# The four 16-wide-head attentions of an eight-layer network rewritten: stacked contraction, scores made twice

**Trace summary.** One profiled execution on the slowest core, in us unless ns is written; L12 is line 12 of the kernel. 1 busy time (PEld: TensorE's weight loads), 2 busy tenths in 40 slices (PEclk: granted clock), 3 DMA queues, 4 the chain that ended last, 5 costly groups with the idle time before them and its releaser, 6 DMA issues. The chain is left out here.

```text
span 2328.5 us, 38160 instructions
## 1 busy us (share of the span) xinstructions
PE 1912.5 (82%) x12474; PEld 1471.5 (63%) x12474; DVE 1402.6 (60%) x2736; ACT 803.7 (35%) x2173; POOL 373.5 (16%) x338
## 2 busy tenths in 40 slices
PE   0599999994884828999699999996888496699987
PEld 0255655563663526777588888885777374488874
DVE  3466666655565256887667667667777223477772
ACT  1254444441442313434234333333334132143330
POOL 0000000000000114221123223222231102322310
PEclk9999999996896868999799999997989698699995
DMA  4000000004101120000111111102321601100000
GB/s 164 29 12 8 7 7 7 0 0 138 34 0 32 60 62 19 14 13 1 51 41 36 53 37 47 43 19 70 90 67 32 211 6 44 52 15 14 7 7 18
DMA packets 73645, 91.09 MB, mean 39 GB/s; under 512 B 12242, under 2 KB 61515, under 8 KB 73292
## 3 DMA queue, kind: packets, MB, share of 16 engines
q1 hardware_dynamic: 69644, 78.84, 11.0%
q0 software_dynamic: 3904, 11.01, 1.4%
HBM read 81.58 MB, written 8.26 MB: 39 GB/s over the span
## 5 line engine op out<-in xcount | busy, mean ns | idle before, releaser
L734 ACT ACTIVATE a_probs<-ps,a_nmax 112x375 f32<-112x375 f32 (+1 forms) x512 | 290.7, 571 | 373.0 <-DVE a_nmax L917 361.5
L902 DVE COPY a_probsT<-ps 125x336 f32<-125x336 f32 (+1 forms) x512 | 250.2, 500 | 128.4 <-PE ps L601 128.1
L601 PEld LDWEIGHTS ps<-ident,a_probs 112*125 112x125 f32 (+1 forms) x1536 | 230.0, 190 | 100.3 <-issue 77.1
L601 PE MATMUL ps<-ident,a_probs 112*125 112x112 f32 (+1 forms) x1536 | 256.0, 277 | 37.4 <-DVE a_probsT L902 37.0
L917 DVE TENSOR_REDUCE a_nmax<-ps 112x2 f32<-112x750 f32 (+1 forms) x256 | 239.2, 935 | 35.9 <-PE ps L642 15.4
L1267 PE MATMUL ps<-e_x_high,e_w_high 128*114 128x448 f32 (+1 forms) x432 | 160.9, 373 | 23.7 <-DVE e_down_low L1392 14.1
L638 PE MATMUL ps<-a_k_high,a_qm_high 128*112 128x376 f32 x384 | 163.5, 426 | 12.3 <-POOL a_k_low L514 9.8
L1269 PE MATMUL ps<-e_x_high,e_w_low 128*114 128x448 f32 (+1 forms) x432 | 159.5, 369 | 0.0
L1268 PE MATMUL ps<-e_x_low,e_w_high 128*114 128x448 f32 (+1 forms) x432 | 159.4, 369 | 0.0
L218 PE MATMUL ps<-ident,xn 112*128 112x112 f32 x144 | 29.2, 397 | 155.4 <-DVE xn L178 143.4
L503 POOL TENSOR_TENSOR a_qm_low<-a_q_low,a_mask 128x896 fp32r<-128x896 f32 x48 | 108.2, 2274 | 261.4 <-DVE a_q_low L885 261.4
(11 more groups left out here) (340 smaller groups left out, 4067.7 us busy)
## 6 DMA issues: line engine op xcount, KB each, us to landing
e_w_loaded<-in_L_ffn_W SPq DMA_DIRECT2D x36, 341.0 KB
e_up<-in_L_ffn_W SPq DMA_DIRECT2D x16, 512.0 KB, 7.4
e_down<-in_L_ffn_W SPq DMA_DIRECT2D x16, 512.0 KB, 9.1
a_cT<-in_ctxT SPq DMA_DIRECT2D x16, 375.0 KB, 3.0
e_down_loaded<-in_L_ffn_W SPq DMA_DIRECT2D x18, 228.0 KB
e_up<-in_L_ffn_w SPq DMA_DIRECT2D x8, 512.0 KB, 10.0
e_down<-in_L_ffn_w SPq DMA_DIRECT2D x8, 512.0 KB, 9.8
sorted_out<-e_rows POOLq DMA_DIRECT2D x28, 128.0 KB, 2.0
```

The source lines that it names most:

```text
L601: last = nc.tensor.transpose(ps[0:kt, PT_BANKS[k % PTS], t * TQ:(t + 1) * TQ], probs[:, k % 4, at:at + kt], ident[0:TQ, 0:TQ])
L734: nc.scalar.activation(probs[:, k % 4, :], ps[0:TQ, k % 4, 0:nk], ACT.Exp, bias=nmax[:, p, k:k + 1], accum_out=sums[:, p, k:k + 1]).then_i ...
L902: nc.vector.tensor_copy(probsT[0:rows, k % 8, :], ps[0:rows, PT_BANKS[k % PTS], 0:NT * TQ]).then_inc(pT_copied, 1)
```

**Timings so far.**

- median of 3: 2327.77 us (2325.82 to 2328.49)
- the profiled execution's own time: 2330.31 us, span 2328.5 us, mean granted clock 0.905
- PE / PEld busy: 1912.5 us (82%) / 1471.5 us (63%)
- DVE / ACT / POOL busy: 1402.6 us (60%) / 803.7 us (35%) / 373.5 us (16%)
- L601 PE transposes of the probabilities: x1536, 256.0 us busy, mean 277 ns
- L902 DVE copies of them: x512, 250.2 us busy, mean 500 ns
- L734 ACT exponentials: x512, 290.7 us busy, mean 571 ns
- L917 DVE maxima: x256, 239.2 us busy, mean 935 ns
- L638, L639, L640 PE score products: x384 each, 163.5, 131.8 and 131.3 us busy
- sorted_out<-e_rows, stores issued by POOL: x28, 128.0 KB each, 2.0 us from issue to landing

**Task.**

```python
def _mha(x, wi, bi, wo, bo):                      # "self"; the others differ in q, k, v and the scale
    qkv = x @ wi.T + bi
    q, k, v = jnp.split(qkv, 3, axis=-1)
    q, k, v = (heads(q), heads(k), heads(v))       # B, 16 heads, rows, 16
    scores = jnp.einsum('bhqd,bhkd->bhqk', q, k) / jnp.sqrt(jnp.asarray(hd, x.dtype))
    attn = jax.nn.softmax(scores, axis=-1)
    o = jnp.einsum('bhqk,bhkd->bhqd', attn, v)
    return o.transpose(0, 2, 1, 3).reshape(B, S, D) @ wo.T + bo
```

**Patch.** The four attentions get a function of their own, `heads_of_16`. The columns of q and k are reordered so that a transfer can lay a head's 16 rows at any partition. Each head gets 64 rows: three groups of 16 for the parts (queries high, high, low; keys high, low, high, so that one product has all three terms) and 16 rows of which two hold the negated maximum in two parts against ones (a third the key mask in rope). Two heads share 128 partitions. GpSimd issues the transfers that stack them, six for each batch's keys and for each half of the queries. The scores are made by query, two heads at a time, for the maximum alone; a small transpose turns the maxima and a transfer puts them into the query stack. Then the scores are made again by key (125 x 112, the maximum already taken off), the exponential writes the probabilities in the layout that the value product wants, and a row of ones in the values (17th column) gives the sums. Queries of all batches are projected ahead of the first batch. Scores of the next batch run during a batch. The weights of the sorted expert layers are loaded in those layers' own block, the second pass after the first up-projection.

```diff
+def heads_of_16(nc, core, tag, kind, A, x, gate, xn, xnT, before, out=None):
...
+    PAIRS, U, W = H // 2, 2, 4 * TQ
+    hd, wide = 16, 32
+    nk = TQ if self_ else CK
...
+    S_BANKS, ST_BANKS, PIECE_BANKS, OUT_BANK = (0, 1), (2, 3, 4), (5, 6), 7
+    KS = 1 if self_ else 3
+
+    scores_at = {k: [k] for k in range(8)} if raw else {k: [2 * k, 2 * k + 1] for k in range(4)}
+    rounds_at = {k: k for k in range(ROUNDS)} if NT == 3 else {0: 0, 3: 1}
+    where = {"linear": {0: ["k0"], 1: ["R"], 2: ["k1"], 3: ["m0", "O"], 4: ["v0"], 5: ["m1"], 6: ["v1"]},
+             "rope": {0: ["k0"], 1: ["s0", "R"], 2: ["k1"], 3: ["s1", "m0", "O"], 4: ["v0"], 5: ["m1"], 6: ["v1"]},
+             "raw": {0: ["m1"], 1: ["R"], 3: ["O"], 4: ["m0"]},
+             "self": {1: ["R"], 2: ["v0"], 3: ["m0", "O"], 5: ["m1"]}}[kind]
+    ahead = {"k0": 2, "k1": 2, "s0": 2, "s1": 2, "v0": 1, "v1": 1, "m0": 1, "m1": 0 if raw else 1, "R": -1, "O": -1}
+    FIRST = -2 if own_k else -1
+    order = [(name, it + ahead[name]) for it in range(FIRST, B + 1) for k in range(8) for name in where.get(k, [])
+             if 0 <= it + ahead[name] < B]
+    number = {piece: i for i, piece in enumerate(order)}
+
+    def pieces(it, k):
+        return [(name, it + ahead[name]) for name in where.get(k, []) if 0 <= it + ahead[name] < B]
...
+        q_stack = sb("q_stack", [P, PAIRS, N], FP32R)
+        k_stack = [sb(f"k_stack{s}", [P, PAIRS, wide_k], FP32R) for s in range(KS)]
+        v = [sb(f"v{s}", [kt, NT, H, wide]) for s in range(2)]
...
+            def stack(to, high, low, landed, swap):
+                for j in range(2):
+                    for at, source in ((0, high), (16, high if swap else low), (32, low if swap else high)):
+                        pool.dma_start(to[64 * j + at:64 * j + at + 16], source(j)).then_inc(landed, 16)
+
+            def stack_queries(chunk):
+                cols = slice(chunk * 4 * TQ, (chunk + 1) * 4 * TQ)
+                pool.wait_ge(q_low_ready, 2 * chunk + 2)
+                stack(q_stack[:, :, cols], lambda j: q_high[:, j, cols], lambda j: q_low[:, j, cols], q_landed[chunk], True)
+                if self_:
+                    pool.wait_ge(k_low_ready, 2 * chunk + 2)
+                    stack(k_stack[0][:, :, cols], lambda j: k_high[:, j, cols], lambda j: k_low[:, j, cols], k_landed[chunk], False)
+
+            def stack_keys(n):
+                if raw or rope:
+                    pool.wait_ge(k_low_ready, n + 1 if raw else KD * n + KD)
+                else:
+                    was_read(pool, "k0", n)
+                    was_read(pool, "k1", n)
+                if n >= KS:
+                    pool.wait_ge(round_ready, ROUNDS * (n - KS + 1))
+                to = k_stack[n % KS]
+                stack(to[:, :, 0:CK], lambda j: k_high[:, j, :], lambda j: k_low[:, j, :], k_landed[n % KS], False)
+                if rope:
+                    for j in range(2):
+                        pool.dma_start(to[64 * j + 50:64 * j + 51, :, 0:CK], bcast(hidden[:, n, :], 1, PAIRS)).then_inc(k_landed[n % KS], 16)
+
+            def add_maxima(n, u):
+                was_read(pool, f"m{u}", n)
+                for j in range(2):
+                    pool.dma_start(q_stack[64 * j + 48:64 * j + 50, 4 * u:4 * u + 4, cut(n)],
+                                 nmT[u][8 * j:8 * j + 8, :]).then_inc(nm_landed[u], 16)
...
+                else:
+                    if rope and it + 2 < B:
+                        turned_keys(it + 2)
+                    if it + 1 < B:
+                        add_maxima(it + 1, 0)
+                    if rope and it + 2 < B:
+                        low_keys(it + 2)
+                    if own_k and it + 2 < B:
+                        stack_keys(it + 2)
+                    if it + 1 < B:
+                        add_maxima(it + 1, 1)
...
+            def first_projections():
+                for i in range(4):
+                    chunk, j = divmod(i, 2)
+                    for k in range(KD):
+                        last = nc.tensor.matmul(ps[:, i, 0:W], wq[:, k, j * P:(j + 1) * P], xnT[:, k, chunk * W:(chunk + 1) * W],
+                                                start=k == 0, stop=k == KD - 1)
...
+                elif kind == "m":
+                    pe.wait_ge(nm_ready, U * n + i + 1)
+                    last = nc.tensor.transpose(bank[0:16, 0:TQ], nm2[:, i, :, :, :].rearrange("q j c p -> q (j c p)").bitcast(FP32), ident[0:TQ, 0:TQ])
+                elif kind == "R":
+                    pe.wait_ge(heads_copied, n + 1)
+                    last = nc.tensor.matmul(bank[:, 0:W], sel[:], heads_raw[:], start=True, stop=True)
+                elif kind == "O":
+                    pe.wait_ge(headsT_ready, n + 1)
+                    for s in range(4):
+                        last = nc.tensor.matmul(bank[0:TQ, 0:D], headsT[:, cut(s)], wo[:, s, :], start=s == 0, stop=s == 3)
+                last.then_inc(piece_ready, 1)
+
+            def scores(n, p):
+                g = PAIRS * n + p
+                if p == 0:
+                    queries_landed(pe, chunk_of(n))
+                    keys_landed(pe, n)
+                if g:
+                    pe.wait_ge(max_ready, g)
+                for j in range(2):
+                    rows = slice(64 * j, 64 * j + 64)
+                    last = nc.tensor.matmul(ps[0:TQ, S_BANKS[j], 0:TQ if self_ else wide_k], q_stack[rows, p, cut(n)], keys_of(n)[rows, p, :], start=True, stop=True)
+                last.then_inc(scores_ready, 1)
...
+            def round_(n, r):
+                u, t = divmod(r, NT)
+                at, rows = tiles[t]
+                g = ROUNDS * n + r
+                if t == 0:
+                    maxima_landed(pe, n, u)
+                if g:
...
+                for p in range(4):
+                    for j in range(2):
+                        part = slice(64 * j, 64 * j + 64)
+                        last = nc.tensor.matmul(ps[0:rows, ST_BANKS[(2 * g + j) % 3], p * TQ:(p + 1) * TQ], keys_of(n)[part, 4 * u + p, at:at + rows],
+                                                q_stack[part, 4 * u + p, cut(n)], start=True, stop=True)
+                last.then_inc(round_ready, 1)
...
+                for j in range(2):
+                    s = 2 * j + u
+                    for t, (at, rows) in enumerate(tiles):
+                        for i in range(4):
+                            h = 4 * s + i
+                            last = nc.tensor.matmul(ps[i * wide:(i + 1) * wide, OUT_BANK, cut(s)], v[n % 2][:, t, h, :],
+                                                    probsT[0:rows, t, h * TQ:(h + 1) * TQ], start=t == 0, stop=t == NT - 1)
+                last.then_inc(heads_ready, 1)
...
+            def slot(it, k):
+                mine = scores_at.get(k, []) if 0 <= it + 1 < B else []
+                for p in mine[:1]:
+                    scores(it + 1, p)
+                if 0 <= it < B and k in rounds_at:
+                    round_(it, rounds_at[k])
+                for p in mine[1:]:
+                    scores(it + 1, p)
+                for name, n in pieces(it, k):
+                    piece(name, n)
+                if 0 <= it < B and k in (4, 7):
+                    outputs(it, (4, 7).index(k))
+
+            if own_q:
+                first_projections()
+            for it in range(FIRST, B + 1):
+                for k in range(8):
+                    slot(it, k)
...
+                for j in range(2):
+                    nc.scalar.activation(probsT[0:rows, t, (8 * j + 4 * u) * TQ:(8 * j + 4 * u + 4) * TQ], ps[0:rows, ST_BANKS[(2 * g + j) % 3], 0:W],
+                                         ACT.Exp).then_inc(probs_ready, 1)
...
+            def maximum(n, p):
+                u, i = divmod(p, 4)
+                dve.wait_ge(scores_ready, PAIRS * n + p + 1)
+                if n and i == 0:
+                    dve.wait_ge(nm_ready, U * (n - 1) + u + 1)
+                v_.tensor_reduce(nmax[:, u, :, i], ps[0:TQ, S_BANKS[0]:S_BANKS[1] + 1, 0:nk], AX.X, ALU.max, negate=True).then_inc(max_ready, 1)
+                if i == 3:
+                    dve.wait_ge(max_ready, PAIRS * n + p + 1)
+                    if n:
+                        made(dve, f"m{u}", n - 1)
+                    v_.tensor_copy(nm2[:, u, :, 0, :], nmax[:, u, :, :]).then_inc(nm_high_ready, 1)
+                    dve.wait_ge(nm_high_ready, U * n + u + 1)
+                    v_.tensor_tensor(nm2[:, u, :, 1, :], nmax[:, u, :, :], nm2[:, u, :, 0, :].bitcast(FP32), ALU.subtract).then_inc(nm_ready, 1)
...
+                elif kind == "m":
+                    if n:
+                        maxima_landed(dve, n - 1, i)
+                    read(v_.tensor_copy(nmT[i][:], bank[0:16, 0:TQ]), name, n)
+                elif kind == "R":
+                    read(v_.reciprocal(recip[:], bank[:, 0:W]), name, n)
+                    was_read(dve, name, n)
```

(98 more changed lines are left out.)

378 lines of the change are left out of this document (367 added, 11 removed).

**Outcome.** Slower: a run takes 15.1% more time than it did.

The changed kernel takes 2675.59 us (2672.66 to 2686.74), against 2327.48 before: a ratio of 1.151, 95% interval [1.148, 1.154]. It is slower by 348 us, and above the predicted range of 2055 to 2250.

What follows compares the result with a forecast made beforehand. TensorE was taken to set the pace in the three split attentions; batch gains of 240 us less 40 for prologues and 25 for expert weights gave 175 net, 2153. Predicted 2150 us, range 2055 to 2250.

Steps and rivals of the forecast that it cites:

- Prologues of 10 us each: Ahead of each of the four attentions: projecting and stacking all queries costs 10 us each, 40 in all.
- The batches gain 240 us: Batches of linear, raw, rope and self fall to 19, 16.5, 20 and 10 us, gaining about 55, 75, 55, 55.
- VectorE comes to about 12 us a batch and doesn't bind; product and maximum take 12 us: In a batch: VectorE keeps eight 0.93 us maxima; product and maximum alternate, 1.5 us a pair, other work falling between.
- TensorE's costs, taken from rows at a granted clock of 1.00: Per head on TensorE: transposes 0.32 us, score products 0.24 + 0.17 + 0.17; new products about 0.32; 0.34 us goes.
- Weights that no longer load under the attention, 10 to 15 us each for two layers: In two sorted expert layers: 8 MB of weights no longer load under the attention, costing 10 to 15 us each.
- The strongest way to end slower, 2390 us: GpSimd's twelve transfers a batch land in series, 2.0 us each: 24 us a batch, split attentions gain nothing; slower 0.10.
- self keeps its 55: In the self-attention: batches fall to 10 us, a gain of about 55 us within the 240.

**Why the prediction was wrong.**

The main cause is the stacking of queries and keys by transfers, in the three attentions over the context (linear, raw and rope) and in the self-attention. Each head's 16 rows are laid into 64 by six transfers for a batch's keys and for each half of the queries, all issued by GpSimd and landing one after the other, 1.6 us for 187.5 KB and 2.0 us for 224 KB, and they stand in series with the work: ahead of the first batch of each attention, and between one batch and the next. With the key transfers of the last five batches of each context attention left out, the kernel took 2566 us in place of 2676. With two transfers in place of six for each stack (and memsets for the constant rows) it took 2502. The time from layer norm to the first score product, 79 us over the four attentions before, is 246 after: 167 of the 348 us lost, where I had put 40. The rest of the attentions lost 181 us, where I had 240 to gain.

Point by point:

- *Prologues of 10 us each.* The term was mis-sized fourfold: +46, +34, +45 and +42 us. Two waits make it up. The constant rows are loaded by the same queue within the layer norm's own block, and the first projection waits 17 us (self), 21 (linear) and 28 (rope) from the layer norm's end, where it waited 4, 3 and 11 before; then 12 stacking transfers (14 in rope) land ahead of the first score, 23 to 29 us with TensorE idle in these three. The projections of all queries, which I had thought of, take 8 us in linear. The first maxima, 3.5 KB, then wait behind the transfers that are left (13.8 us of idle TensorE in self), or the second batch's keys do (9.3, 7.8 and 11.9 us in linear, raw and rope), and the first batch loses 59 us more over the four.
- *The batches gain 240 us.* This is the step that failed most. I took the transfers to run beside the batch, and took TensorE's work for its length. A batch starts with the scores of the next one, whose keys are projected, split and stacked during the batch before. A linear batch is 21.7 us from its start to the issue of the first maxima, with the next keys right behind, and 12.8 us from there until these have landed. That makes 34.5 us against 27.6 before. GpSimd's order, maxima first, is 4.8 us of it at most; the keys are not ready sooner than 18 us into the batch. In rope the keys are rotated and split first and are issued 28 to 33 us into the batch: 42 to 46 us against 30.7. There the preparation of the keys takes about as long as the 28 to 31 us of a batch that waits for no keys, and the transfers' 12 us come on top; with two transfers in place of six a batch still took 37 to 40. Only raw, whose keys need no projection, gained (20 to 27 against 25 to 26). The batches before were also read too short, 25 to 27 us from stretches that take in the quick last ones: in mid-run they were 27.6 us in linear and 30.7 in rope.
- *VectorE comes to about 12 us a batch and doesn't bind; product and maximum take 12 us.* I saw that one pair of PSUM banks makes them alternate, and then didn't charge it. With the key transfers gone a linear batch still took 26.4 to 28.0 us, as before the change. A second pair of banks took 70 us off that kernel, and a copy in place of the reciprocal of the sums another 111. The reciprocal was in no sum of mine: 2.96 us for 128x448, once a batch, in VectorE's order ahead of a maximum that TensorE waits for.
- *TensorE's costs, taken from rows at a granted clock of 1.00* (2.4 GHz). The mean was 0.59 to 0.75 in the changed attentions, in turns of 1.00 and of 0.50 (1.2 GHz). With two pairs of banks the clock fell at 1088.4 us, within a 2.85 us wait for the reciprocal, and the key projection behind it took 2.87 us; the same four instructions took 1.53 us in a stretch granted 1.00. So a wait on the chain can be paid a second time in the work behind it, and taking 75 us of reciprocals away gave 111. Not every fall is one wait's doing: in the kernel without later key transfers the clock fell 2.4 us ahead of such a wait.
- *Weights that no longer load under the attention, 10 to 15 us each for two layers.* Wrong: +1.6 and -3.2 us. They land while the tokens are sorted, the last at 822.0 us in the first of the two layers, where the first product that reads them starts at 828.2.
- *The strongest way to end slower, 2390 us.* The right mechanism, transfers one after the other in GpSimd's queue, at the right price of about 2 us. It was priced as a chain parallel to the batch (24 us against 27), and given 0.10. Put in series, 12.8 us behind the 21.7 us that a batch was measured to need to reach the issue, it makes 34.5 us. Its sum was off too: from 2328 us, with 65 us for prologues and weights, it is 2393 with no gain anywhere, but 2338 if self keeps its 55.

Without the key transfers of later batches, with two pairs of banks and without the reciprocal the kernel still took 2385 us: the attentions are 115 us shorter than before outside their starts, and the starts, which that kernel keeps, take back 175 (254 us from layer norm to first score over the four, against 79). That the starts alone would account for the rest was not tried.

**What to carry to other kernels.**

When operands are rearranged by transfers, draw the loop from the start of a batch to the start of the next, through every queue that works in order, and add what lies on it; a transfer of one buffer set ahead is only hidden if its issue doesn't wait for the batch that it should run beside. A small transfer that the next step waits for should not share an in-order queue with large ones. Price TensorE's remaining work at either level of its clock when waits come in ahead of it, and look for the one slow operation in a reused engine's order before calling that engine free.

**What the runs showed of the hardware.**

The stacking transfers, from SBUF to 16 partitions of SBUF, moved 105 to 126 GB/s and kept the DMA engines full while they did (600 to 645 us of the changed kernel):

```profile
DMA  9999999999999999999999999999999999999900
GB/s 108 121 110 116 113 115 121 115 123 105 120 110 123 118 116 121 108 112 118 123 108 120 121 112 113 116 118 124 112 126 115 120 110 123 118 120 124 30 3 0
DMA packets 3383, 4.89 MB, mean 109 GB/s; under 512 B 672, under 2 KB 3382, under 8 KB 3382
...
q0 software_dynamic: 3382, 4.87, 152.3%
```

The share is of packet time, and packets overlap. Packets of 1500 B in GpSimd's queue took 264 ns on the mean over the run; packets of 1500 B from HBM, in SyncE's queue, took 83 ns in the kernel before. So the rate is a property of these transfers and not of GpSimd's issue, which is done after 12 us. Nor is it the source alone: the constant rows of the self-attention, 448 KB each from HBM into 16 partitions by the same queue, landed 3.6 to 4.5 us apart (102 to 127 GB/s), while 512 KB of expert weights from HBM into 128 partitions, in SyncE's queue, landed 1.4 to 2.1 us apart. The Trainium skill's page "SBUF — State Buffer", section "Door 1: The DMA port swizzle", says that a transfer's bandwidth follows from how many of the 16 ports its partitions reach, and by its table a run of 16 partitions reaches four; with the 435 GB/s that its page "DMA: Bandwidth & Descriptors", section "Specifications", gives for all sixteen, that is an estimate of 109 GB/s. The measured 105 to 126 GB/s lie near that, most of them up to a sixth above it; no run here spread the rows over other partitions, so the cause is not shown.

VectorE's reciprocal of 128x448 takes 2.96 us, 4.7 times the copy of the same size (0.625 us).
